# TensorE's waits filled with short bf16 matmuls on zeros, in place of three groups of fp32 fillers

### Which function is being tuned?

```python
x = x + _L0_conv_ref(_ln_c(x), ...)      # projection, 3x3 depthwise conv, offsets and mask by x1 @ off_w,
                                         # bilinear samples at the offsets, weighted sum, out_w
t = t + _L0_ffn_ref(_ln_t(t), ...)       # gate, softmax, top 2 of 8 experts, gelu(x @ W1) @ W2
x = x + _L1_conv_ref(_ln_c(x), ...)      # 1x1 conv, 3x3 conv for offsets, bilinear samples,
                                         # depthwise 3x3 over the samples, 3x3 conv
t = t + _L1_ffn_ref(_ln_t(t), ...)       # top 1 of 8 experts with a capacity, relu(x @ w1 + b1) @ w2 + b2
```

### Which lines change?

A new function, `idle_columns`, runs bf16 matmuls on the tile of zeros (both operands are zeros). It is called at eleven points of TensorE's program, two of them between the two halves of a group of transposes. Three calls of `keep_clock`, with 1, 3 and 2 fp32 matmuls, are replaced by 16, 44 and 6 of the new ones; the calls with 4, 4 and 3 stay. In all 142 bf16 matmuls come in and 6 fp32 ones go. The 28 behind the clearing of the tables run with neither start nor stop, so they add zeros to bank 0, which already holds zeros. No other engine's program changes.

```diff
--- before.py
+++ after.py
@@ -690,6 +690,15 @@
                 for _ in range(n):
                     mm(bank(free_bank, 0, P, [1, 512]), ident[:, :], zero[:, 0:512], start=True, stop=True)
 
+            zeros = zero[:, :].bitcast(BF16)
+
+            def idle_columns(n, free_bank, width=512, first=True):
+
+
+                for _ in range(n):
+                    mm(bank(free_bank, 0, P, [1, width]), zeros[:, 0:P], zeros[:, 0:width], start=first, stop=first,
+                       skip_group_check=not first)
+
             def transposes(k, src, ready, done_before, halves=range(2), m=C):
 
                 pe.wait_ge(sem("ident"), 1)
@@ -698,6 +707,8 @@
                     for j in range(HJ * h, HJ * h + HJ):
                         last = tr(bank(h, 0, m, [1, P], off=(j % HJ) * P), src(j), ident[:, :])
                     last.then_inc(sem("xT_ps"), 1)
+                    if h == halves[0] and k in IDLE_BETWEEN:
+                        idle_columns(*IDLE_BETWEEN[k])
 
             def normalised(j):
                 return xn[:, j, 0, :]
@@ -719,6 +730,7 @@
             project(w_in[:, :], 2, C, "img0_ps", 1)
             pe.wait_ge(sem("zero_set"), 1)
             keep_clock(4, 4)
+            idle_columns(13, 4)
             pe.wait_ge(sem("x1T"), 1)
             pe.wait_ge(sem("w_offm"), 48)
             for j in range(J):
@@ -739,6 +751,7 @@
                 last = mm(bank(wx, 0, P, [1, A_PITCH]), ident[:, :], zero[:, 0:A_PITCH], start=True, stop=False,
                           skip_group_check=True)
             last.then_inc(sem("a_clear"), 1)
+            idle_columns(28, 0, A_PITCH, False)
 
             def table_sum(n, px):
                 dx, dy = A_ORDER[n]
@@ -767,12 +780,14 @@
                     pe.wait_ge(sem("off_max"), 1)
                     pe.wait_ge(sem("row_copied"), 3)
                     tr(bank(2, 0, 1, [1, P]), flagf[:, 0:1], ident[:, :]).then_inc(sem("off_maxT"), 1)
+            idle_columns(7, 4)
             transposes(2, lambda j: o_tok[:, j, :], "o_tok", 0)
+            idle_columns(1, 4)
             pe.wait_ge(sem("w_o0"), 16)
             project(w_out[:, :], 2, C, "x1_ps", 2)
 
 
-            keep_clock(1, 4)
+            idle_columns(16, 4)
             transposes(3, lambda j: xn[:, j, :, :], "xn", 1, m=P)
             pe.wait_ge(sem("w_ffn0"), W_FFN0)
             for j in range(J):
@@ -889,6 +904,7 @@
                 last = tr(bank(2 + j // 4, 0, P, [1, 72], off=(j % 4) * P), V(fslab, 0, j, [[1, 72], [J, P]]),
                           ident[0:72, 0:72])
             last.then_inc(sem("off1_ps"), 1)
+            idle_columns(14, 6)
             pe.wait_ge(sem("off_max"), 2)
             tr(bank(6, 0, 1, [1, P]), flagf[:, 1:2], ident[:, :]).then_inc(sem("off_maxT"), 1)
 
@@ -936,7 +952,7 @@
                 return last
 
             pe.wait_ge(sem("tents1"), 1)
-            keep_clock(3, 3)
+            idle_columns(44, 3)
             for i in range(N_ITEMS):
                 add_products(i)
                 ci, part = i // 3 - 1, i % 3
@@ -984,7 +1001,7 @@
                 last = mm(bank(4, 0, P, [1, E], off=j * E), bigv(XN2 + j * P, [1, P], p=C), w_g1[0:C, :],
                           start=True, stop=True)
             last.then_inc(sem("gate_ps"), 2)
-            keep_clock(2, 7)
+            idle_columns(6, 7)
 
             def expert_masks(u):
 
@@ -1648,6 +1665,7 @@
 
 
 DVE_TENTS = 2
+IDLE_BETWEEN = {3: (4, 4), 5: (2, 4)}
 
 LAST = (slice(0, 4), slice(4, J))
 FINISH_AT = (4, 7)
```

### Where does the old version spend its time?

One profiled execution on the slowest core, in us unless ns is written; L12 is line 12 of the kernel. 1 busy time (PEld: TensorE's weight loads), 2 busy tenths in 40 slices (PEclk: granted clock), 3 DMA queues, 4 the chain that ended last, 5 costly groups with the idle time before them and its releaser, 6 DMA issues.

```text
span 295.1 us, 2939 instructions
## 1 busy us (share of the span) xinstructions
PE 234.4 (79%) x908; PEld 134.6 (46%) x910; DVE 196.2 (66%) x476; ACT 57.0 (19%) x94; POOL 140.1 (47%) x196
## 2 busy tenths in 40 slices
PE   0959298988988789978883586889899788899990
PEld 0725096763336642224531142457578746343430
DVE  7767779979875387573309859998977144326286
ACT  1411924210001164513111000010101301310100
POOL 5300009786951509713404929999996010000560
PEclk9997969999996579999995769999999997799997
DMA  3529970000000000000166000000000000000000
GB/s 114 160 50 187 203 196 0 0 0 3 1 1 0 0 1 3 0 0 0 26 154 125 0 1 0 0 1 3 0 0 0 2 0 0 1 2 0 0 18 18
DMA packets 5759, 9.37 MB, mean 32 GB/s; under 512 B 2390, under 2 KB 2926, under 8 KB 5742
## 3 DMA queue, kind: packets, MB, share of 16 engines
q1 hardware_dynamic: 5742, 9.18, 13.3%
HBM read 7.48 MB, written 1.69 MB: 31 GB/s over the span
## 4 chain that ended last, share of the span: by engine, by line
PE 40%; DVE 30%; POOL 15%; issue 6%; ACT 5%; DMA 1%; DVEq 1%; POOLq 0%; ACTq 0%
POOL ring L265 12%; PE ps L1011 5%; PE ps L906 5%; PE ps L746 4%; PE ps L764 3%; DVE ps L1176 3%; PE ps L876 3%; DVE big L279 3%; PE ps L932 2%; DVE cm L1123 2%; DVE xn L1079 2%; PE ps L699 2%; PE ps L813 2%; DVE ring L287 2%; PE ps L727 2%
## 5 line engine op out<-in xcount | busy, mean ns | idle before, releaser
L265 POOL TENSOR_TENSOR ring<-big 128x384 f32<-128x384 f32 x72 | 59.2, 861 | 9.4 <-PE ps L906 4.6
L297 POOL TENSOR_TENSOR big<-big 128x512 f32<-128x512 f32 x30 | 32.0, 1095 | 38.6 <-ACT big L621 32.9
L906 PE MATMUL ps<-ring,ident 128*128 128x384 f32 x100 | 38.0, 523 | 10.2 <-POOL ring L265 5.7
L746 PE MATMUL ps<-ring,ident 128*128 128x192 f32 x126 | 26.4, 362 | 8.6 <-DVE ring L287 8.4
L1484 DVE TENSOR_TENSOR ps<-ps,ring 128x384 f32<-128x384 f32 x46 | 25.8, 562 | 9.6 <-PE ps L906 8.4
L906 PEld LDWEIGHTS ps<-ring,ident 128*128 128x128 f32 x100 | 19.1, 202 | 26.3 <-DVE ring L265 7.2
L746 PEld LDWEIGHTS ps<-ring,ident 128*128 128x128 f32 x126 | 22.6, 208 | 12.8 <-DVE ring L287 12.8
L433 POOL TENSOR_TENSOR rstd<-veps,mhalf 128x4 f32<-128x4 f32 x8 | 8.3, 1032 | 39.3 <-DVE veps L1075 39.2
L691 PE MATMUL ps<-zero,ident 128*128 128x512 f32 x34 | 22.7, 815 | 1.6 <-DVE big L1402 1.6
L554 POOL TENSOR_TENSOR big<-big 128x256 f32<-128x256 f32 (+1 forms) x12 | 7.6, 635 | 34.4 <-DVE big L1562 33.7
L265 DVE TENSOR_TENSOR ring<-big,ps 128x384 f32<-128x384 f32 x36 | 19.5, 546 | 0.1
(11 more groups left out here) (270 smaller groups left out, 397.5 us busy)
## 6 DMA issues: line engine op xcount, KB each, us to landing
big<-pad SPq DMA_DIRECT2D x8, 392.0 KB, 9.5
big<-pad SPq DMA_DIRECT2D x8, 240.0 KB, 5.5
w<-in_w_dram SPq DMA_DIRECT2D x2, 512.0 KB
w<-in_w_dram SPq DMA_DIRECT2D x2, 256.0 KB
pad<-img SPq DMA_DIRECT2D x8, 64.0 KB, 2.1
pad<-zero SPq DMA_DIRECT2D x1, 484.0 KB, 3.9
pad<-zero SPq DMA_DIRECT2D x1, 400.0 KB, 4.5
x<-in_x_dram SPq DMA_DIRECT2D x1, 256.0 KB, 2.6
```

What stands on the lines that cost most here:

```text
L265: return eng.tensor_tensor(V(ring, 0, slot * SP, [[1, P], [NJ * C, 3], [C1, NJ * G1], [1, C1]]), bigv((py + dy) * SLAB1 + (dx + j0) * C, [ ...
L297: return eng.tensor_tensor(dst, bigv(wy * SLAB0 + wx * C, [C0, J * G0], [1, C0]), table, ALU.mult)
L746: return mm(bank(px + dx, 0, P, [1, 3 * J * G0], off=dy * J * G0), ident[:, :], ring[:, slot + 3 * px * J * G0:slot + 3 * (px + 1) * J * G ...
L906: mm(bank(1 + i % 2, 0, P, [1, SP]), ident[:, :], ring[:, slot * SP:slot * SP + SP], start=(n == 0), stop=(n == len(srcs) - 1)).then_inc(s ...
```

### How fast was the old version?

| what | value |
|---|---|
| times of the runs | 291.98, 294.44 and 295.67 us, median 294.44 |
| span of the profiled execution | 295.1 us (no separate time is recorded for it) |
| mean granted TensorE clock | 0.907 |
| PE (matmul) busy | 234.4 us, 79% |
| DVE (VectorE) busy | 196.2 us, 66% |
| POOL (GpSimd) busy | 140.1 us, 47% |
| ACT (ScalarE) busy | 57.0 us, 19% |
| chain that ended last | PE 40%, DVE 30%, POOL 15%, issue 6%, ACT 5%, the rest under 2% each |

### Did it help?

Run time went down by 2.7%.

The changed kernel takes 286.03 us (285.12 to 287.33) where the kernel before takes 293.74 us (291.98 to 295.67): a ratio of 0.973, with a 95% interval of 0.967 to 0.980. That is 7.7 us less, against 7.3 us forecast from a median of 294.4 us. On two other occasions the ratios were 0.970 [0.965, 0.975] and 0.974 [0.971, 0.978].

A forecast was written before the change was run, and what follows sets the result against it. No engine was taken to bound the whole kernel; the chain passes between them. Terms of 2.0, 2.8, 1.8 and 1.5 us sum to 8.1; 7.3 us off 294.4 gives 287.1 us, range 282.8 to 292.0.

The forecast's parts named there:

- The offset projection and first table sums, 2.0 us.: Offset projection and first table sums: full clock removes 1.5 and 2.3 us TensorE time, but VectorE takes over; 2.0 us.
- Output projection, transposes and gate, 2.8 us.: After the first sampling: projection (1.95 us) and gate (3.30 us), at clock 0.50, double in speed with the transposes; 2.8 us.
- The second sampling, 1.8 us.: Start of second sampling: first six records, 4.2 us on the chain, halve; GpSimd gets its slots 1.8 us sooner.
- The fp32 fillers before the masks that hold the chain, 1.5 us.: Before the expert masks: fp32 fillers hold the chain 3.71 us; six bf16 ones take 1.5 to 3; gain 1.5 us.
- The allowance of 0.8 us for what other engines absorb: Whole kernel: VectorE and GpSimd absorb part of the 8.1 us sum, so 7.3 us is taken off.
- The way to a slower kernel: Before second sampling: 44 fillers at half speed mostly, sampling 6 to 8 us late, about 297 us; slower by over 2%: 0.07.
- That the 44 fit their wait: Before second sampling: 44 bf16 fillers take about 10.6 us, ending at 170.6, just when the wait ends at 170.57.

### Why was the prediction right, and where its sizes were off?

The forecast was 7.3 us less, to 287.1 us, and 286.03 us was measured, 7.7 us less. **The cause of the gain is TensorE's clock.** The fillers raised its mean from 0.907 to 0.986, and most of the work behind TensorE's waits runs at 2.4 GHz instead of 1.2. With the three groups of fp32 fillers removed and nothing put in, the kernel took 295.86 us beside 295.4 us of before (ratio 1.002 [0.998, 1.006]), and the clock did not rise (0.896 to 0.908). With the bf16 fillers added and those fp32 ones kept, it took 289.84 us. With fp32 fillers of the same length in place of the bf16 ones it took 289.2 us beside 294.89 us of before, so it is not the type or the shortness of the fillers either. The Trainium skill says the same in "TensorE: Matmul & The Clock Gate", Part 1: "the default state is throttled, and activity releases the throttle." The traces agree: with fillers taken out ahead of them again, the table sums, the gate and the 44 fillers each ran at 0.50.

Term by term, against the two profiled executions, which differ by 11.7 us, about 2 to 4 us more than the medians do. Stages are timed by VectorE's instructions, which are the same in both kernels:

1. *The offset projection and first table sums, 2.0 us.* Measured 4.0 us in the two traces, and without the two groups of fillers there (13 and 28) the kernel took 289.42 us, VectorE being 3.8 us behind at the end of the stage. TensorE's own two terms were right, 1.6 us for 1.5 and 2.5 for 2.3. The deduction was wrong, by half: I took VectorE, busy for 6.35 of 8.70 us, as what would take over. In fact it waited between its products for TensorE to free slots (0.61 and 0.72 us) and once for ScalarE, which had waited for TensorE itself (0.95 us), and at full clock it is busy for 8.23 of 8.30 us. Some of the 4.0 us is chance: in the kernel with only fp32 fillers removed, the projection ran at full clock with no change there, and gained the same 1.6 us.
2. *Output projection, transposes and gate, 2.8 us.* Measured 3.0 us, from the last step of the first sampling to the gate's logits. But 0.8 us went again in the experts. There TensorE waits 2.9 us for ScalarE, the clock is 0.53 behind it, and four records take 1.95 us on the chain. I had not looked at what the earlier arrival would meet. Filling that wait and four shorter ones gave 285.11 us against 287.1 us on the same chip; how much of it is this wait alone was not run.
3. *The second sampling, 1.8 us.* 2.0 us in the first trace; the first six sums took 2.22 us instead of 4.22. But two further traces of the same kernel show the clock at 0.50 from about 155 to 158 us, and there it is 1.1 us less. The term holds as an upper value.
4. *The fp32 fillers before the masks that hold the chain, 1.5 us.* Measured 3.4 us, and the reason was wrong: I counted the shorter hold and left out the clock. Taking the fp32 fillers away gave 0.1 us in this stage, since TensorE then waits 1.60 us and works on at half speed. Keeping them, with the clock held up ahead of them, cost only 0.2 us more than six bf16 ones. The gain is the clock in the gate, the fillers and the first masks: without the 7 and the 2 bf16 fillers ahead of the gate, it took 3.56 us for 1.95 and the kernel 289.0 us.

So the mechanism was right, and that the sum came out within 0.4 us of the gain is in part luck. The terms of 8.1 us were read from a slow execution of the kernel before and taken off a median 2.4 us below it; in that pair of traces the same stages gave 12.4 us, less 0.8 in the experts. The allowance of 0.8 us for what other engines absorb is not seen as such; what stands in its place is the new dip in the experts and the executions in which the clock falls all the same.

*The way to a slower kernel*, that the 44 fillers start at half speed and hold the sampling back by 6 to 8 us, was right in kind and wrong in size. Without the 14 ahead of them they took 11.75 us instead of 9.67, and the kernel 287.62 us, 1.7 us more. I had taken half speed for most of their length, but the clock was back 4.5 us after the first of them.

*That the 44 fit their wait* was luck too. At the forecast's 0.25 us each they take 11.0 us, not the 10.6 us that it says, and it left out two records of sums (0.81 us) that stand between them and the wait's end. By its own price they would have overrun. They measured 0.22 us each (9.67 us in all) and ended with 0.27 us to spare. It matters: with 60 in place of 44 the kernel took 288.48 us, and VectorE's sums of the sampling came 2.9 us later.

### What carries over to other kernels?

Where the chain goes back to TensorE after a wait, read the granted clock behind the wait first; where it is 0.50, halve that work's time and count it as the gain of filling the wait, unless the next engine is busy in the whole stretch. An engine that shows idle time between its pieces may be waiting for TensorE's slots, and then takes nothing off the gain. Make the filler end just before the data arrive: too few gave the cold clock back (3 fp32 matmuls, then 7 us idle, and nothing was won), too many are paid almost one for one (16 more, of 0.22 us each, cost 2.9 us). After such a change look for the next wait through which the chain runs, since a dip can lie there: in the experts TensorE's wait grew from 1.1 to 2.9 us, and 0.8 us of the gain went. The price of a term and the median that it is taken off should come from executions of the same kind: here the trace was 2 to 3 us slower than the median.

### What did the runs show of the hardware?

- The clock's falls are not tied to the program alone. Three executions of the changed kernel had 283.4, 286.1 and 285.7 us of span, and the clock fell near 155 us in two of them, with the same wait of 1.74 us ahead. With five more waits filled it stayed at 1.00 there and up to the last slice in the one profile taken; with fillers at the start besides, it was 0.50 from 239.2 to 242.6 us, with the same instructions ahead. The Trainium skill, in Part 1 of "TensorE: Matmul & The Clock Gate", calls the window in which TensorE's activity is watched "free-running", not reset when the kernel starts. Falls that differ between executions of one program fit that; no run here shows the window itself.
- TensorE starts at half speed, though the record of the granted clock says 1.00 from the beginning. Four records of the first transposes took 1.09 us, and 0.63 us with nine fillers ahead of them; those nine took 4.02 us, 0.45 each against 0.22 later. In the changed kernel the weight loads of the first fp32 fillers start 0.85 us apart up to 16.0 us and 0.43 us apart behind it. So the clock's record is to be checked against durations in the first microseconds.
- fp32 fillers keep the clock as bf16 ones do (289.2 us, before 294.89 us), but come in steps of about 0.9 us (three in 2.79 us). The bf16 ones, of 0.22 us, fit waits of 0.3 to 0.6 us.
- VectorE's products of two SBUF operands slow down beside GpSimd's. Of the same nine, those that began before GpSimd's products took 0.45 us each and those behind that 1.09 us. In the changed kernel two came before, and the mean is 949 ns; where GpSimd began its products 1.0 us later, five did, and the mean is 735 ns (groups by line, changed kernel and then the one with fp32 fillers of the same time):

```profile
L279 DVE TENSOR_TENSOR big<-big 128x288 f32<-128x288 f32 x9 | 7.9, 949 | 0.0
```

```profile
L279 DVE TENSOR_TENSOR big<-big 128x288 f32<-128x288 f32 x9 | 6.0, 735 | 0.0
```

  "SBUF — State Buffer", in "Who interferes with whom", of the Trainium skill says that a `tensor_tensor` with both inputs in SBUF contends with GpSimd's reads. The traces agree as far as they go; no run here takes GpSimd away.
